# Biases of k, v and output: picked rows against a full-height block under a matrix of ones

## The edit

`bias_rows` and `pick` become one block `bias_blocks` of 128 rows and 768 columns: VectorE multiplies the picking matrix by the bias rows, spread over the six pieces, so that each column holds the three parts of its bias and zeros elsewhere. A matmul with a 128 x 128 matrix of ones as the stationary operand adds the column sums to every token: one of 512 columns for each kv tile in place of four of 128, one of 256 for each output tile in place of two. The multiply stands on VectorE after the first `turn1_out`; the copy of the bias rows ahead of it is gone. GpSimd makes the picking matrix over all 128 partitions in place of 18.

```diff
-        pick = attw[0:3 * NB, 2048:2432].bitcast(BF16)
-        bias_rows = attw[0:3 * NB, 2432:2496].bitcast(BF16)
+        bias_blocks = attw[:, 2048:2432].bitcast(BF16)
...
-        pick_f = wgu[:, 2 * SLOT_GU:].bitcast(F32)[0:3 * NB, 0:NB * P].rearrange("p (n m) -> p n m", n=NB)
+        pick_f = wgu[:, 2 * SLOT_GU:].bitcast(F32)[:, 0:NB * P].rearrange("p (n m) -> p n m", n=NB)
...
-                g.tensor_copy(pick, pick_f.rearrange("p n m -> p (n m)")).then_inc(pick_made, 1)
+                g.tensor_copy(bias_blocks, pick_f.rearrange("p n m -> p (n m)")).then_inc(pick_made, 1)
...
                     if b < 0 and t == 0:
-                        pe.wait_ge(pick_made, 1)
                         pe.wait_ge(bias_made, 1)
-                    for n in range(4):
-                        ins = te.matmul(att_bank(KV_USES[t])[:, n * P:(n + 1) * P], pick[:, n * P:(n + 1) * P], bias_rows, start=False, stop=(n == 3))
-                    ins.then_inc(att_done, 1)
+                    te.matmul(att_bank(KV_USES[t])[:, :], ones16[:, :], bias_blocks[:, 0:4 * P], start=False, stop=True).then_inc(att_done, 1)
...
-                            for n in range(2):
-                                at = (t % 2) * D + n * P
-                                ins = te.matmul(att_bank(OUT + h)[:, at:at + P], pick[:, (4 + n) * P:(5 + n) * P], bias_rows, start=False, stop=(n == 1))
+                            ins = te.matmul(att_bank(OUT + h)[:, (t % 2) * D:(t % 2 + 1) * D], ones16[:, :], bias_blocks[:, 4 * P:6 * P], start=False, stop=True)
...
+            def spread_bias():
+
+                dve.wait_ge(pick_made, 1)
+                dve.wait_ge(bias_turned, 1)
+                blocks = bias_blocks[0:3 * NB].rearrange("p (n m) -> p n m", n=NB)
+                rows = max_ps[0:3 * NB, 2 * P:3 * P].rearrange("p (o m) -> p o m", o=1).to_broadcast([3 * NB, NB, P])
+                v.tensor_tensor(blocks, rows, blocks, ALU.mult).then_inc(bias_made, 1)
...
                         weight_lo()
-                        dve.wait_ge(bias_turned, 1)
-                        v.tensor_copy(bias_rows, max_ps[0:3 * NB, 2 * P:3 * P]).then_inc(bias_made, 1)
...
+                    if b < 0:
+                        spread_bias()
```

## The computation

```python
def attention(x):
    qkv = x @ Wqkv_w.T + Wqkv_b
    q, k, v = (32 heads of 8 channels each)
    a = jnp.einsum('bthd,bshd->bhts', q, k)
    ctx = jnp.einsum('bhts,bshd->bthd', a, v)
    ...   # group norm over each head's channels and tokens, times gn_w, plus gn_b
    return ctx @ out_w.T + out_b

x = x + layernorm(attention(layernorm(x)))
x = x + layernorm(ffn(layernorm(x)))    # shared expert + top 2 of 8 experts
```

## Baseline

| what | value |
|---|---|
| time, median of 3 (lowest to highest) | 875.77 us (875.72 to 877.48) |
| span of the profiled execution | 872.1 us (its own time was not kept beside it; the timed runs are the line above) |
| TensorE busy | 789.6 us, 91% |
| VectorE busy | 587.9 us, 67% |
| ScalarE busy | 486.1 us, 56% |
| granted clock of TensorE, mean | 0.977 of full speed |
| kv bias matmuls (L986) | 128, 220 ns mean each |
| output bias matmuls (L1020) | 64, 220 ns mean each |
| VectorE, one operation of 256 columns (L1210) | 484 ns mean |

### Profiler output for the unedited kernel

One profiled execution on the slowest core, in us unless ns is written; L12 is line 12 of the kernel. 1 busy time (PEld: TensorE's weight loads), 2 busy tenths in 40 slices (PEclk: granted clock), 3 DMA queues, 4 the chain that ended last, 5 costly groups with the idle time before them and its releaser, 6 DMA issues.

```text
span 872.1 us, 21202 instructions
## 1 busy us (share of the span) xinstructions
PE 789.6 (91%) x6653; PEld 640.3 (73%) x6654; DVE 587.9 (67%) x1591; ACT 486.1 (56%) x1068; POOL 290.6 (33%) x316
## 2 busy tenths in 40 slices
PE   2689999999999999666699999999999999999991
PEld 1347677777777776554588888888888888888880
DVE  7458797979797977898577644455555555555553
ACT  1255757574848486632366655565656565655552
POOL 3010000000010100034255555555555555555542
PEclk9989999999999999999899999999999999999996
DMA  4105252535353424230324564646464646475744
GB/s 187 49 24 176 61 187 62 187 81 168 73 176 89 161 85 141 94 89 19 80 56 69 74 99 75 123 75 146 73 141 77 145 73 145 74 134 84 133 51 96
DMA packets 102691, 90.10 MB, mean 103 GB/s; under 512 B 63760, under 2 KB 94224, under 8 KB 101456
## 3 DMA queue, kind: packets, MB, share of 16 engines
q1 hardware_dynamic: 87648, 68.45, 27.3%
q0 software_dynamic: 14976, 20.78, 17.1%
HBM read 48.70 MB, written 27.39 MB: 87 GB/s over the span
## 4 chain that ended last, share of the span: by engine, by line
PE 73%; DVE 17%; ACT 4%; issue 3%; DMA 2%; POOL 1%; SPq 0%; ACTq 0%; DVEq 0%; POOLq 0%
PE ps L910 40%; PE ps L925 18%; PE ps L981 5%; PE ps L1016 3%; DVE wgu L1270 3%; PE ps L975 2%; DVE hf L1210 2%; ACT wgu L772 2%; DVE wdn L1270 1%; PE ps L986 1%; DVE st L1382 1%; DVE wdn L1515 1%; DVE hT L1220 1%; PE ps L951 1%; PE ps L1020 1%
## 5 line engine op out<-in xcount | busy, mean ns | idle before, releaser
L910 PE MATMUL ps<-xhl,wgu 128*128 128x256 f16 x3102 | 386.0, 274 | 12.9 <-DMA xhl<-attw 6.8
L910 PEld LDWEIGHTS ps<-xhl,wgu 128*128 (+1 forms) x3102 | 302.2, 98 | 55.6 <-issue 8.8
L1210 DVE SCALAR_TENSOR_TENSOR hf<-ps,sc,silu 128x256 f32<-128x256 f32 x330 | 159.7, 484 | 196.9 <-ACT silu L724 171.3
L724 ACT ACTIVATE silu<-ps,sc 128x256 f32<-128x256 f32 x275 | 130.1, 474 | 239.8 <-PE ps L910 239.6
L925 PE MATMUL ps<-wdn,hT 128*128 (+1 forms) x1870 | 252.8, 273 | 9.5 <-DVE hT L1220 7.0
L925 PEld LDWEIGHTS ps<-wdn,hT 128*128 128x128 f16 x1870 | 181.6, 98 | 34.5 <-DVE hT L1220 6.0
L673 POOL DMA_INDIRECT acc_d<-ysb,gst x78 | 128.9, 1652 | 44.5 <-POOL gst L669 30.9
L606 POOL TENSOR_TENSOR rstd<-ve,mhalf 128x4 f32<-128x4 f32 (+1 forms) x32 | 30.6, 959 | 315.5 <-DVE ve L1195 292.9
L1220 DVE TENSOR_TENSOR hT<-hf,hT 128x256 f16<-128x256 f32 x275 | 114.9, 418 | 1.7
L738 ACT CAST hT<-hf 128x256 f16<-128x256 f32 x275 | 109.7, 399 | 8.8 <-DVE hf L1210 7.1
L662 POOL DMA_INDIRECT attw<-xn_d,gst x78 | 80.1, 1027 | 44.5 <-POOL gst L658 32.6
(11 more groups left out here) (239 smaller groups left out, 764.7 us busy)
## 6 DMA issues: line engine op xcount, KB each, us to landing
wgu<-in_gu SPq DMA_DIRECT2D x8, 1408.0 KB, 6.2
att<-in_x SPq DMA_DIRECT2D x16, 512.0 KB, 5.1
wdn<-in_dn SPq DMA_DIRECT2D x8, 768.0 KB, 8.3
x_d<-att SPq DMA_DIRECT2D x8, 512.0 KB, 2.9
xn_d<-wgu SPq DMA_DIRECT2D x8, 512.0 KB, 3.4
acc_d<-ysb SPq DMA_DIRECT2D x16, 256.0 KB, 3.2
att<-x_d SPq DMA_DIRECT2D x8, 512.0 KB, 5.0
att<-acc_d SPq DMA_DIRECT2D x7, 512.0 KB
```

The costliest lines, as they stand in the source:

```text
L724: a.activation(silu[:, c % 2 * TW:(c % 2 + 1) * TW], gu_ps[c % 2][:, 0:TW], ACT.Silu, scale=scale_of(slot, 0)).then_inc(silu_made, 1)
L910: ins = te.matmul(o, slot_gu(slot, hw, k, j), x(hx, k), start=(n == 0), stop=(n == len(TERMS) - 1))
L1210: v.scalar_tensor_tensor(out=hf[lo:P, c % 2 * TW:(c % 2 + 1) * TW], in0=up, scalar=scale_of(slot, 1, lo, P), in1=silu[lo:P, c % 2 * TW:(c ...
```

## Timing with the edit

New time over old: 0.9834, so faster.

The changed kernel takes 861.35 us (860.65 to 862.64, four runs) against 875.97 us (875.72 to 877.48) for the kernel before: a ratio of 0.9834, 95% interval 0.9822 to 0.9846, or 14.6 us less.

The account below looks back on a forecast made before the run. TensorE was taken to set the pace where the change acts. Savings of 6.9 us (kv bias) and 9.6 us (output bias) sum to 16.5; about four fifths, 13.5 us, arrive, giving 862.3 us, range 857.5 to 869.

Parts of the forecast that it names:

- TensorE set the pace: Steady batches: the chain of waits runs through TensorE without a gap for about 30 of a batch's 43 us.
- a kv bias: Bias matmuls of each kv tile: cost falls from 0.43 to 0.215 us, saving 6.9 us over 32 tiles.
- an output tile: Bias matmuls of each output tile: cost falls from 0.41 to 0.11 us, saving 9.6 us over 32 tiles.
- The sum: TensorE time saved by the kv and output biases together: 16.5 us.
- four fifths of it: Whole kernel: 13.5 of 16.5 us arrive; VectorE around the output product and ScalarE's evictions take the rest back.
- VectorE's new multiply: Setup, while TensorE works on q: at most 1.45 us, replacing a 0.28 us copy, at no cost.
- the way to the other side: Batches: saved TensorE time becomes VectorE waits; setup delays weight maxima 0.6 us; 876.5 us (within 0.2% 0.04, slower 0.03).
- The milder rival: Bias matmuls: gap stays, only chain streaming shrinks (0.33 us per kv bias); 869 us, no chance of its own given.

## Review

### Why the prediction was right, and where a step missed

**The main cause.** TensorE set the pace of the attention batches, and each bias of 18 rows stood as a detour in a stream of products 128 rows high. Going there and back cost 0.21 us per kv tile and 0.29 per output tile on top of the streaming of the bias columns, and the change takes the detour away. With the new single matmul cut back to 18 rows the kernel took 873.56 us, 0.999 of the kernel before (0.998 to 1.000); with full height but four and two matmuls as before it took 861.79, against 861.35 for the change. At full height, making one matmul out of four or two is worth 0.20 us of a batch's 1.98, and at 18 rows 0.05; the height is worth the rest.

**The price of the detour, read from starts.** The prediction took a kv bias for 0.43 us, not for the 0.33 that the chain put on its line nor for the four times 0.22 that its durations would add up to, because the next product starts 1.72 us after the tile's first one and the six products account for only 1.29. After the change the same distance is 1.51 us: saved 0.21, as forecast. For an output tile it took 1.27 less four products, 0.41, and forecast 0.30 saved; tiles two to four show 1.27 against 0.98, 0.29 saved. The sign to look for is in the weight loads: in front of the 18-row load the loading side stands idle for 0.42 us with nothing to wait for ("issue"), and load and matmul start at the same time; in front of the full-height load there is no idle time, and it starts 0.21 us ahead of its matmul. Whether what the engine does in the gap is a drain is argued, not shown; the runs show the gap and that it goes with the height. The Trainium skill's page "TensorEngine Tiling (Array Packing)", under Key Properties, states that changing the tiling mode, not just the tile, drains TensorE. The traces agree with that, if 18 rows count as another mode than 128: 0.21 us for the way there and back beside fp16 products, 0.29 beside fp32 ones.

**What arrives.** The sum was 16.5 us, and the prediction let four fifths of it arrive, since VectorE and ScalarE would take the rest back. The size (862.3 against 861.35) was near, the reason was wrong, and so the nearness was in part luck. In the steady batches 1.98 of the forecast 2.06 us arrive; VectorE, busy for 36.42 of the shorter 40.95 us, took back nothing that can be seen, and the parts for kv (0.87) and output (1.12) add up without loss. What is missing in a batch comes from the first output tile, which saves 0.20 and not 0.30 (1.27 to 1.07): it comes after the transposes, and its first weight load isn't hidden behind them in either kernel, a wait that the forecast had counted to the bias.

**The opening.** The profiles lie 12.1 us apart, 4.4 short of the sum, and about half of that is lost ahead of the steady batches. The first gate scaling starts at 47.17 us, only 0.16 earlier than before, though the four first kv tiles save 0.86 and the q products start 0.44 earlier, most of it since the copy of the bias rows no longer stands ahead of them. The timeline shows why; before (twelve q products, then the first of kv), then after (the same, with weight loads in between):

```profile
19.53 4.06 PE L975 MATMUL ps<-att,attw 128*128 128x512 f16 x12 [1.66 <-DVE att L1361]
...
23.43 1.46 PE L981 MATMUL ps<-attw,att 128*128 128x512 f16 x6
```

```profile
19.09 5.29 PE L974 MATMUL ps<-att,attw 128*128 128x512 f16 x12 [1.29 <-DVE att L1361]
...
22.48 0.15 PEld L974 LDWEIGHTS ps<-att,attw 128*128 128x128 f16 x1 [0.28 <-issue]
22.91 0.15 PEld L974 LDWEIGHTS ps<-att,attw 128*128 128x128 f16 x1 [0.28 <-issue]
...
24.19 1.49 PE L980 MATMUL ps<-attw,att 128*128 128x512 f16 x6
```

The q products took 23.43 - 19.53 = 3.90 us before and 24.19 - 19.09 = 5.10 after. In the slow part they follow each other by 0.43 us (22.48 to 22.91), half the pace of 0.215; the kernel before left that pace in the seventh of them, this execution only after all twelve. With the single matmul cut back to 18 rows, a program that is the same up to its first bias matmul, the same products took 4.62, so it varies between executions. It goes with the clock: each trace's first record of the granted clock, at full speed, stands where the pace doubles, at 22.18 us before, 24.25 after and 23.35 with 18 rows.

The first output tiles lose their gain in the same way. From their first product to the next batch's q products they take 5.76 us before (44.54 to 50.30) and 5.75 after (44.38 to 50.13), where steady tiles save 1.1; the granted clock stood at its lower level until 46.1 us before and until 48.1 after. The stretch from 46.2 to 48.2 us, before and then after (length, busy time and instructions of TensorE, weight loads, VectorE, ScalarE, GpSimd, then granted clock, DMA share, GB/s):

```profile
46.20:48.20 2.00, 2.00 (x11) 1.32 (x11) 1.66 (x3) 2.00 (x2) 0.00 (x0) 1.00 0.00 0
```

```profile
46.20:48.20 2.00, 2.00 (x8) 1.46 (x7) 1.66 (x3) 2.00 (x2) 0.00 (x0) 0.51 0.00 0
```

Why the clock changes level at another time in each execution is open, and so is how much of this the median times carry.

**VectorE's new multiply.** It was forecast at 1.45 us at most and at no cost; it took 0.94 (from 18.96), ended more than five microseconds ahead of the first bias matmul (25.52), and cost nothing that shows. The first weight maxima behind it start 0.41 us later (19.82 against 19.41), the delay that the way to the other side had counted at 0.6; the first gate scaling didn't start later for it.

**The other side.** Slower or the same would have needed the saved TensorE time to turn wholly into waits for VectorE; the steady batch, 1.98 us shorter with TensorE as full as before, rules that out. The milder rival, by which the gap stays and only the streaming shrinks (869 us), falls with the idle time ahead of the weight load, which is gone.

**What stays open.** Behind the seventh gate scaling nothing of the gain is left at the end: from there to the last instruction the profiles take 547.1 us (325.0 to 872.1) and 547.5 (312.6 to 860.0), though the forecast counted four output tiles there, 1.2 us. The chain shows that they did save it; the seventh gate scaling, the first of the four tiles and VectorE's sum with the layer's input behind them, before and then after:

```profile
325.00 3.28 DVE wgu L1270 x2
336.52 1.13 PE ps L1016 x4
349.58 1.24 DVE att L1421
```

```profile
312.56 3.28 DVE wgu L1272 x2
324.09 1.13 PE ps L1012 x4
336.04 1.24 DVE att L1423
```

The sum stands 24.58 us behind the scaling before and 23.48 after, 1.10 earlier. It is lost behind that. One place is seen: between 342 and 344 us the changed kernel's profile has a granted clock of 0.50, where the profile before has 1.00 from the sum to 364 us. Whether that is all of it, and whether other executions lose it too, one profile each doesn't tell.

### What to carry to other kernels

A small matmul inside a dense stream is priced by the distance between the starts of its neighbours less their own pace, not by its duration or by its line in the chain. Where it has fewer rows than its neighbours, look at the idle time ahead of its weight load: filling the rows with zeros up to the neighbours' height can cost nothing and take the detour away, here 14.6 of 876 us for 64 bias additions. Merging small matmuls comes second: at full height four matmuls of 128 columns cost nearly what one of 512 does.

### What the runs showed of the hardware that was not expected

- At full height, matmuls of 128 columns with a weight load for each followed each other by 0.058 us, though a load is shown with 98 ns; the duration of these loads, which all bring the same ones, isn't the distance at which they follow each other.
- One trip from full-height fp16 products to an 18-row matmul and back cost the same 0.43 us per kv tile, streaming and all, with four matmuls of 128 columns as with one of 512: it is paid per trip, not per matmul.
- In the opening, fp16 products followed each other at half pace, 0.43 us for 512 columns, in a stretch whose row gives the granted clock as 1.00 (changed kernel; columns as in the rows from 46.2 us):

```profile
22.00:24.20 2.20, 2.20 (x7) 0.77 (x6) 2.20 (x2) 0.65 (x1) 0.00 (x0) 1.00 0.00 0
```

0.43 us for 512 columns is the pace of 1.2 GHz: in the same trace the kv products from 55.49 us on follow each other by 0.43 too, and there the row of 56 to 58 us gives 0.50. The trace has no record of the clock ahead of 24.25 us, and for a stretch without one the row reads 1.00; at the start the distance of starts tells the clock, and the row doesn't.
